# Waits for a count that the engine has already seen are left out of the token layers

## The chip, the cores and the metric

One Trainium2 chip, all eight of its cores. Each core runs the same program on four of the 32 batch entries, and no core talks to another. The time is the device time of the slowest core. Within a core five engines have their own instruction streams: TensorE (PE; its weight loads are listed as PEld), VectorE (DVE), ScalarE (ACT), GpSimd (POOL) and SyncE (SP, which issues the transfers). They meet only through semaphores: an engine adds one to a semaphore when an instruction has finished, and another waits until it has reached a count. The counts only rise.

## The reference

Four layers of cross attention follow each other on `x` (32 x 128 x 512) and a context of the same width, in float32:

```python
# layer 0, over columns: softmax over the 512 columns
A = softmax(Mn^T @ Mm);  x = conv(Wo, Ml @ A^T) + x_c      # Mn, Mm: 1x1 convolutions of instance-normed inputs
# layer 1, 32 query heads on 8 key heads
x = layer_norm(softmax(q @ k^T * scale + mask) @ v @ Wo + bo + x)
# layer 2, 16 heads, context layer-normed first
x = x + tanh(gate) * (softmax(mask(q @ k^T * scale)) @ v @ Wo^T)
# layer 3, 16 heads, keys and values from context and x together, then an MLP of width 2048
out = rms_norm(softmax(mask(q @ k^T / 32)) @ v @ out_w + out_b + x)
y = gelu(out @ mlp_w1 + b1) @ mlp_w2 + b2 + x
```

## The kernel before, in words

The work of layers 0 to 3 up to the MLP is one long loop over slots, written out when the program is built. A tile is 128 queries by 512 scores; there are 16 tiles of layer 0 (numbers -16 to -1) and 80 of the sessions (layer 1 to 3, two groups of two batch entries each). In slot `s` TensorE makes the scores of tile `s` (`column_scores` L813 to L821, or four tiles together in `scores` L846), turns the probabilities of tile `s - 3` (`turn_probs`, L856), weighs values with a finished set of four (`column_weigh` L866, `weigh` L888 and L900), and runs the jobs that the table `PLACED` puts there: projections for queries, keys, values and outputs (`make`; a projection to 32-bit accuracy is `split_product`, three matmuls L72, L73, L74 for each of four chunks) and transposes of activations (L780). Jobs and turned tiles take the three PSUM banks `t_mm0` to `t_mm2` in turn. VectorE takes maxima with the mask (`maxima`: a MEMSET L1173, then L1176), inverts sums (L1183), empties banks and does the norms (L1210 to L1242); ScalarE takes exponentials (L1033), empties other banks (L1017, L975 to L1008) and rounds weights (L156); GpSimd scales probabilities (L1333) and makes the low halves of weights (L165).

The order on each engine is fixed by the tables; only the waits decide when something starts. Each helper names all that it needs. `turn_probs` waits for `scaled` and for `mm_kept` of its bank; `make` waits for the weights (`split_lo_done`), for the banks of all jobs that it reads (`jobs.wait_kept`), and for its own bank; `weigh` waits for four turned tiles and the banks with its values; `exponentials` waits for `max_done` and for the tile that used its slot of the ring before. Many of these counts have been waited for by the same engine a little earlier, or are lower than such a one. The helpers `at_least` (L65), `Jobs.wait_kept` (L110) and `wait_result` pass the engine on. When the program is built, an instruction carries one wait itself, and the others that stand before it become instructions that only wait, with one or two waits each. The wait that an instruction carries is the first that the code names; those behind it stand in the wait-only instructions.

Counted from the built programs, the wait-only instructions are 323 on TensorE, 196 on ScalarE, 175 on VectorE and 11 on GpSimd, 705 in all. The MLP (`Mlp`, from 314 us on) and the streaming of weights (`Stream`) have waits of their own.

Of the kernel before, what the change touches and what calls it, by code (L numbers as in the profile page):

```python
# [60 lines left out]
def as_f32(ap):  # L61
    return ap.bitcast(F32)

# [430 lines left out]
def layers(core, out):  # L494
# [29 lines left out]
    with ExitStack() as stack:  # L524
# [190 lines left out]
        def _(pe):  # L715
            def weight(name):
                return [chunks(t[:, :], DC) for t in core.weight(name)]

            def make_columns(job):
                w, _, b = job  # L720
                to = mm[jobs.bank(job)]
                if w == "V":
                    pe.wait_ge(l0.c_loaded[b], 16)
                    pe.wait_ge(l0.fold_kept, 2)
                else:
                    pe.wait_ge(l0.normed[b][1 if w == "Mn" else 0], 1)
                at_least(pe, mm_kept[jobs.bank(job)], jobs.before(job))
# [7 lines left out]
                if w == "Mm" and b == 0:  # L735
                    pe.wait_ge(core.cols_loaded, 16)
                    pe.matmul(sc[2][:, 0:P], l0.Wl, l0.WoT, start=True, stop=True)
                    pe.matmul(sc[3][:, 0:1], l0.WoT, core.col("bl"), start=True, stop=True).then_inc(l0.folded, 1)
# [3 lines left out]
            def make(job):  # L742
                kind, e = job[0:2]
                to = mm[jobs.bank(job)]
                if kind == "u":
                    part, n = divmod(job[1], 4)
                    pe.wait_ge(stream.lo_done, stream.split_by((f"up{part}", 1)))
                    jobs.wait_kept(pe, mm_kept, [("r", 4, b) for b in range(G)])
                    at_least(pe, mm_kept[jobs.bank(job)], jobs.before(job))
# [6 lines left out]
                if layer != 2 and from_context(job):  # L756
                    pe.wait_ge(stream.lo_done, stream.split_by(("ctx", e)))
                if kind == "q" or kind in "kv" and not from_context(job):
                    jobs.wait_kept(pe, mm_kept, [("x", e, b) for b in range(G)])
                if kind in "kv" and layer == 2:  # L760
                    jobs.wait_kept(pe, mm_kept, [("c", e, b) for b in range(G)])
                if kind == "x" and e >= G:
                    wait_result(pe, e - G, job[2])
                elif kind == "x":
                    pe.wait_ge(o_kept, e * G + job[2] + 1)
                if kind == "r":
                    wait_result(pe, e, job[2])
                if kind == "c":
                    pe.wait_ge(c_normed, (e - 2) * G + job[2] + 1)
                if kind == "o":  # L770
                    pe.wait_ge(o_kept, B + e * G + job[2] + 1)
# [3 lines left out]
                at_least(pe, mm_kept[jobs.bank(job)], jobs.before(job))  # L775
# [12 lines left out]
                elif kind == "v" and layer == 1:  # L788
                    jobs.wait_kept(pe, mm_kept, [("w", e, 0)])
# [15 lines left out]
            def column_scores(t):  # L805
                b, q = column_tile(t)
                made = [("Mn", -1, b), ("Mm", -1, b)]
                at_least(pe, exp_done, nth(t - TOGETHER))
                if q == 0:
                    pe.wait_ge(hi_done, max(rounded.index(job) for job in made) + 1)  # L810
# [5 lines left out]
                if q == 0:  # L816
                    jobs.wait_kept(pe, mm_kept, [("Mm", -1, b)])
                pe.matmul(to, n_hi, m_lo, start=False, stop=False)
                if q == 0:
                    jobs.wait_kept(pe, mm_kept, [("Mn", -1, b)])  # L820
                pe.matmul(to, n_lo, m_hi, start=False, stop=True).then_inc(scored, 1)  # L821

            def scores(first):

                e, layer, _, b, _ = tile(first)
                if first == 0:
                    pe.wait_ge(exp_done, nth(-1))
                if first == FIRST[e]:
                    jobs.wait_kept(pe, mm_kept, [job for job in jobs.names if job[0] in "qk" and job[1] == e])
                at_least(pe, max_done, nth(first - 1))  # L830
# [28 lines left out]
            def column_weigh(first):  # L859
                b, _ = column_tile(first)  # L860
                at_least(pe, o_kept, b)
                jobs.wait_kept(pe, mm_kept, [("V", -1, b)])
                jobs.wait_kept(pe, mm_kept, [("t", t) for t in range(first, first + TOGETHER)])
# [10 lines left out]
            def weigh(first):  # L874
# [6 lines left out]
                jobs.wait_kept(pe, mm_kept, [("t", t) for t in range(first, first + TOGETHER)])  # L881
# [23 lines left out]
            def down_free(pe):  # L905

                jobs.wait_kept(pe, mm_kept, jobs.names)
                pe.wait_ge(o_kept, B + UNITS)

            pe.wait_ge(l0.made, 2)  # L910
            spin("fold")
            pe.wait_ge(l0.w_loaded, 16)
            for s in range(-L0_TILES - 2, SLOTS):
                if s == 2 - L0_TILES:

                    pe.wait_ge(l0.fold_kept, 2)
# [15 lines left out]
            pe.wait_ge(max_done, nth(TILES - 1))  # L932
            jobs.wait_kept(pe, mm_kept, [("r", 5, b) for b in range(G)])
# [3 lines left out]
        def _(act):  # L937
            def keep_columns(job):
                w, _, b = job
                k = jobs.bank(job)  # L940
                act.wait_ge(mm_done, jobs.done(job))
                if w == "V":
                    if b >= G:
                        act.wait_ge(weighed, b - G + 1)
                    act.activation(VT[:, b % G, :, :].rearrange("p k c -> p (k c)"), mm[k][:, :], ACT.Copy).then_inc(mm_kept[k], 1)
                else:
                    if b >= G:
                        act.wait_ge(scored, QT * (b - G + 1))
                    hi, name = (Mn[0], "bn") if w == "Mn" else (Mm[0], "bm")
                    act.activation(hi[:, b % G, :], mm[k][:, :], ACT.Identity, bias=core.col(name)).then_inc(hi_done, 1)  # L950
                if w == "Mn" and b == 0:
                    act.wait_ge(l0.folded, 1)
# [3 lines left out]
            def column_norm(b, w):  # L956

                src, to = l0.sources(w)
                act.wait_ge(l0.shift_ready, sorted(shifts).index((b, w)) + 1)
# [10 lines left out]
            def keep(job):  # L970
                kind, e = job[0:2]
                k = jobs.bank(job)
                if kind == "u":
                    act.wait_ge(mm_done, jobs.done(job))
# [6 lines left out]
                if kind == "q" and e == 1:  # L981
                    act.wait_ge(weighed, together(-1))
                if kind in "xcr":
                    b = job[2]
                    act.wait_ge(mm_done, jobs.done(job))
                    hi = turned_to(job)[0]
                    act.activation(hi[:, :, b * P:(b + 1) * P], mm[k][:, :].rearrange("p (c t) -> p c t", c=DC), ACT.Copy).then_inc(hi_done, 1)  # L987
                elif job in KEPT_BY_ACT:
                    act.wait_ge(mm_done, jobs.done(job))
                    if kind == "w":  # L990
                        act.wait_ge(core.cols_loaded, 16)
                        act.activation(v1_turned[:, e, :], mm[k][:, 0:GP], ACT.Identity, bias=core.col("v1")).then_inc(mm_kept[k], 1)
                        return
                    if kind == "v" and layer == 1:
                        act.wait_ge(pads_cleared, e + 1)
# [472 lines left out]
```

## Time and profile before

| | |
|---|---|
| median of 3 runs | 397.26 us (397.19 to 397.51) |
| the profiled execution | 397.47 us |
| its span on core 3, the slowest | 395.6 us |
| spans of the eight cores | 394.7 to 395.6 us |
| TensorE busy with matmuls | 378.3 us, 96% of the span |
| VectorE / ScalarE / GpSimd busy | 65% / 58% / 60% |
| idle of GpSimd before L1333, for VectorE's reciprocal | 63.9 us |

The profile is of one execution on the slowest core, so its rows add up to that execution's own 397.47 us: a span of 395.6 us and 1.9 us around it. An idle engine costs something only where TensorE then waits for it. Instructions that only wait are not listed in the views of the trace; what they cost is seen in the starts of the instructions behind them. A weight load (PEld) precedes every matmul, and the wait of a job is on its first weight load.

### The profile page before, as it was taken

To read this page: it belongs to the slowest core of one execution; us is meant where nothing else is said; L and a number is where in the kernel's file an instruction comes from. 1 tells how busy PE (TensorE), PEld (TensorE's weight loads), DVE (VectorE), ACT (ScalarE), POOL (GpSimd) and SP (SyncE) were. 2 spreads that over 40 slices of the span, in tenths; PEclk is the share of its full clock that TensorE was granted. 3 is DMA by queue.
4 is the path that set the end of the run, shared out by engine and by line. 5 is a ranking of instruction groups with operands and counts; after the bars stand their busy time and mean duration, and the time that the engine had idled before them with its cause. 6 is when DMAs were issued, how large, how long until landed. Compare 5 with 4: busy or idle time off the path is not lost.

```text
span 395.6 us, 9145 instructions; the slowest of 8 cores (394.7 to 395.6 us)
## 1 busy us (share of the span) xinstructions
PE 378.3 (96%) x3172; PEld 317.5 (80%) x3172; DVE 256.3 (65%) x1029; ACT 230.1 (58%) x762; POOL 236.4 (60%) x221
## 2 busy tenths in 40 slices
PE   8899998799998998999999999989999999999996
PEld 6556786588887997798898889877779998888884
DVE  4888548998989688657434744666784699741202
ACT  3587629999888967759426648667673531201100
POOL 2486875989775538878315438787777766750000
PEclk9899999999999999999999999999999999999999
DMA  7715363223301001533301001130212133400002
GB/s 208 250 35 101 107 160 110 86 77 106 110 10 47 2 2 55 185 110 108 108 0 56 2 2 55 54 108 3 81 54 59 50 108 106 159 2 1 0 14 94
DMA packets 9661, 29.51 MB, mean 75 GB/s; under 512 B 1168, under 2 KB 1552, under 8 KB 9616
## 3 DMA queue, kind: packets, MB, share of 16 engines
q1 hardware_dynamic: 9472, 28.91, 24.0%
q8 instruction: 26, 0.43, 0.4%
q14 instruction: 19, 0.16, 0.1%
q10 hardware_dynamic: 144, 0.02, 0.1%
HBM read 27.87 MB, written 1.05 MB: 73 GB/s over the span
## 4 chain that ended last, share of the span: by engine, by line
PE 82%; DVE 5%; POOL 5%; issue 4%; ACT 2%; DVEq 0%; ACTq 0%; POOLq 0%
PE t_mm L72 15%; PE t_mm L74 14%; PE t_mm L73 14%; PE t_mm L856 9%; PE t_sc L846 4%; PE t_o L866 4%; PE t_sc L72 3%; PE t_sc L73 3%; PE t_sc L74 3%; POOL t_probs L1333 3%; PE t_o L900 3%; POOL w_lo L165 2%; PE t_mm L733 2%; ACT t_probs L1033 2%; PE t_mm L780 2%
## 5 line engine op out<-in xcount | busy, mean ns | idle before, releaser
L1333 POOL TENSOR_TENSOR t_probs<-t_probs,t_recip 128x512 f32<-128x512 f32 x96 | 102.3, 1069 | 64.2 <-DVE t_recip L1183 63.9
L165 POOL TENSOR_TENSOR w_lo<-stage,w_hi 128x512 fp32r<-128x512 f32 x74 | 97.6, 1338 | 25.4 <-DVE w_hi L158 19.9
L1033 ACT ACTIVATE t_probs<-t_masked,t_neg_max 128x128 f32<-128x128 f32 (+1 forms) x256 | 106.1, 419 | 6.5 <-DVE t_neg_max L1176 4.2
L1176 DVE CUSTOM_DVE_ANT_0 t_masked<-t_sc,mask 128x128 f32<-128x128 f32 (+1 forms) x256 | 67.3, 319 | 7.8 <-issue 7.7
L72 PE MATMUL t_mm<-turned_hi,w_hi 128*128 128x256 f32 x240 | 70.8, 295 | 0.8 <-DVE turned_lo L1122 0.7
L74 PE MATMUL t_mm<-turned_hi,w_lo 128*128 128x256 f32 x240 | 67.8, 282 | 0.0
L73 PE MATMUL t_mm<-turned_lo,w_hi 128*128 128x256 f32 x240 | 67.8, 282 | 0.0
L856 PE MATMUL t_mm<-identity,t_probs 128*128 128x128 f32 x384 | 58.1, 278 | 5.1 <-POOL t_probs L1333 4.2
L856 PEld LDWEIGHTS t_mm<-identity,t_probs 128*128 128x128 f32 x384 | 43.3, 141 | 18.2 <-POOL t_probs L1333 8.8
L1017 ACT ACTIVATE t_probsT<-t_mm 128x512 f32<-128x512 f32 x62 | 36.8, 593 | 32.0 <-PE t_mm L856 31.1
L1033 ACT ACTIVATION_READ_ACCUMULATOR t_probs<-t_masked,t_neg_max 128x1 f32 x256 | 49.0, 191 | 0.0
L72 PEld LDWEIGHTS t_mm<-turned_hi,w_hi 128*128 128x128 f32 x240 | 45.8, 191 | 2.6 <-issue 1.2
L73 PEld LDWEIGHTS t_mm<-turned_lo,w_hi 128*128 128x128 f32 x240 | 45.9, 191 | 0.4 <-issue 0.2
L74 PEld LDWEIGHTS t_mm<-turned_hi,w_lo 128*128 128x128 f32 x240 | 45.8, 191 | 0.0
L1190 DVE COPY t_probsT<-t_mm 128x512 f32<-128x512 f32 x34 | 23.0, 676 | 16.0 <-PE t_mm L856 15.9
L453 ACT ACTIVATE t_h<-t_sc,cols 128x256 f32<-128x256 f32 (+1 forms) x16 | 9.2, 576 | 33.3 <-PE t_sc L74 31.1
L158 DVE TENSOR_REDUCE w_hi<-stage 128x512 fp32r<-128x512 f32 x40 | 25.0, 676 | 3.7 <-DMA stage<-in_weights 2.0
L469 DVE CAST t_hT_hi<-t_h 128x512 fp32r<-128x512 f32 x16 | 13.4, 838 | 16.7 <-ACT t_h L453 16.7
L1122 DVE TENSOR_TENSOR turned_lo<-t_mm,turned_hi 128x512 fp32r<-128x512 f32 x20 | 13.5, 689 | 14.9 <-ACT turned_hi L987 14.9
L72 PE MATMUL t_sc<-turned_hi,w_hi 128*128 128x256 f32 (+1 forms) x64 | 21.6, 337 | 0.0
L73 PE MATMUL t_sc<-turned_lo,w_hi 128*128 128x256 f32 (+1 forms) x64 | 21.5, 336 | 0.0
L74 PE MATMUL t_sc<-turned_hi,w_lo 128*128 128x256 f32 (+1 forms) x64 | 21.5, 336 | 0.0
(168 smaller groups left out, 795.7 us busy)
## 6 DMA issues: line engine op xcount, KB each, us to landing
stage<-in_weights SPq DMA_DIRECT2D x37, 512.0 KB, 3.5
stage<-in_ctxT SPq DMA_DIRECT2D x4, 512.0 KB, 3.7
t_rows<-in_rows SPq DMA_DIRECT2D x2, 768.0 KB, 6.1
l_c_sb<-in_ctx SPq DMA_DIRECT2D x4, 256.0 KB, 6.6
x_cur<-in_x SPq DMA_DIRECT2D x4, 256.0 KB, 7.3
t_r<-in_ctx SPq DMA_DIRECT2D x2, 512.0 KB, 6.3
out<-t_probsT SPq DMA_DIRECT2D x3, 256.0 KB, 2.2
t_r<-in_rows SPq DMA_DIRECT2D x1, 512.0 KB, 6.9
```

What stands on the lines that cost most here:

```text
L72: pe.matmul(out, w_hi, m_hi, start=first, stop=False)
L73: pe.matmul(out, w_hi, m_lo, start=False, stop=False)
L74: return pe.matmul(out, w_lo, m_hi, start=False, stop=last)
L158: engine.tensor_reduce(out=hi, in_=source(self.stage(n)).unsqueeze(2), axis=AX.X, op=ALU.max).then_inc(self.hi_done[0], 1)
L165: pool.tensor_tensor(lo, source(self.stage(n)), as_f32(hi), ALU.subtract).then_inc(self.lo_done, 1)
L846: last = pe.matmul(scored_to, w, m, start=True, stop=True)
L856: last = pe.transpose(mm[k][:, n * P:(n + 1) * P], probs[:, t % RING, n * P:(n + 1) * P], identity[:, :])
L1017: act.activation(probsT[:, t % TURNED, :], mm[k][:, :], ACT.Copy).then_inc(mm_kept[k], 1)
L1033: last = act.activation(probs[:, t % RING, cols], masked[:, t % RING, cols], ACT.Exp, scale=-1.0, bias=neg_max[:, t % RING, n:n + 1], accu ...
L1176: last = dve.tensor_tensor_reduce(out=masked[:, t % RING, cols], in0=sc[t % TOGETHER][:, cols], in1=mask, scale=-1.0, scalar=-MASKED, op0= ...
L1190: dve.tensor_copy(probsT[:, t % TURNED, :], mm[k][:, :]).then_inc(mm_kept[k], 1)
L1333: pool.tensor_tensor(p, p, recip[:, t % RING, 0:H].unsqueeze(2).to_broadcast([P, H, BANK // H]), ALU.mult).then_inc(scaled, 1)
```

## The change

Each engine's program gets an object `Once` that remembers, for each semaphore, the highest count the engine has waited for. A wait for that count or a lower one is no longer written. All waits of the token layers on TensorE, ScalarE, VectorE and GpSimd go through it; those of the MLP, of `Stream` and of SyncE do not, and are not remembered either. No computing instruction is added, removed or moved.

In the built program 144 wait-only instructions are left on TensorE (of 323), 32 on ScalarE (of 196), 47 on VectorE (of 175) and 4 on GpSimd (of 11): 478 fewer. Where the first named wait is left out, the next becomes the one that the instruction carries itself.

```diff
+class Once:
+    def __init__(self, engine):
+        self.engine, self.passed = engine, {}
+
+    def wait_ge(self, sem, count):
+        if count > self.passed.get(sem.num, 0):
+            self.passed[sem.num] = count
+            self.engine.wait_ge(sem, count)
...
         def _(pe):
+            pe_once = Once(pe)
...
-                jobs.wait_kept(pe, mm_kept, [("x", e, b) for b in range(G)])
+                jobs.wait_kept(pe_once, mm_kept, [("x", e, b) for b in range(G)])
...
-                    pe.wait_ge(stream.lo_done, stream.split_by((name, 0 if name == "kv1" else 1)))
-                at_least(pe, mm_kept[jobs.bank(job)], jobs.before(job))
+                    pe_once.wait_ge(stream.lo_done, stream.split_by((name, 0 if name == "kv1" else 1)))
+                at_least(pe_once, mm_kept[jobs.bank(job)], jobs.before(job))
...
-                pe.wait_ge(scaled, nth(t))
-                at_least(pe, mm_kept[k], jobs.before(job))
+                pe_once.wait_ge(scaled, nth(t))
+                at_least(pe_once, mm_kept[k], jobs.before(job))
...
-                    at_least(pe, o_kept, B + u)
-                    jobs.wait_kept(pe, mm_kept, [job for job in jobs.names if job[0] == "v" and job[1:3] == (e, 0 if layer == 1 else b)])
-                jobs.wait_kept(pe, mm_kept, [("t", t) for t in range(first, first + TOGETHER)])
+                    at_least(pe_once, o_kept, B + u)
+                    jobs.wait_kept(pe_once, mm_kept, [job for job in jobs.names if job[0] == "v" and job[1:3] == (e, 0 if layer == 1 else b)])
+                jobs.wait_kept(pe_once, mm_kept, [("t", t) for t in range(first, first + TOGETHER)])
...
-                act.wait_ge(max_done, nth(t))
-                act.wait_ge(mm_done, jobs.done(("t", t - RING)))
+                act_once.wait_ge(max_done, nth(t))
+                act_once.wait_ge(mm_done, jobs.done(("t", t - RING)))
...
-                    dve.wait_ge(l0.masks_loaded, 3 * 16)
-                    jobs.wait_made(dve, mm_done, [("Mn", -1, B - 1)])
+                    dve_once.wait_ge(l0.masks_loaded, 3 * 16)
+                    jobs.wait_made(dve_once, mm_done, [("Mn", -1, B - 1)])
...
-                dve.wait_ge(scored, nth(t))
-                dve.wait_ge(exp_done, nth(t - RING))
+                dve_once.wait_ge(scored, nth(t))
+                dve_once.wait_ge(exp_done, nth(t - RING))
...
-                pool.wait_ge(recip_done, nth(t))
+                pool_once.wait_ge(recip_done, nth(t))
```

On TensorE, at the key projection that starts at 128.4 us (`t_mm0` of `turned_hi`, the rounded and transposed context; the names in brackets are semaphores), the program of before reads:

```order
L74 MATMUL t_mm1<-turned_hi,w_lo1 128x256
L856 MATMUL t_mm2<-identity,t_probs 128x128 [waits t_mm_kept2,t_scaled]
L856 MATMUL t_mm2<-identity,t_probs 128x128 x3
L72 MATMUL t_mm0<-turned_hi,w_hi1 128x256 [waits t_mm_kept0,split_lo_done,t_mm_kept1]
L73 MATMUL t_mm0<-turned_lo,w_hi1 128x256
```

And now, at the same place:

```order
L87 MATMUL t_mm1<-turned_hi,w_lo1 128x256
L871 MATMUL t_mm2<-identity,t_probs 128x128 [waits t_mm_kept2,t_scaled]
L871 MATMUL t_mm2<-identity,t_probs 128x128 x3
L85 MATMUL t_mm0<-turned_hi,w_hi1 128x256 [waits t_mm_kept0]
L86 MATMUL t_mm0<-turned_lo,w_hi1 128x256
```

The matmuls stand as they stood. Of three waits of the projection one is left, `t_mm_kept0`, and the weight load now carries it itself; the turned tile keeps its two.

On TensorE, where the values of layer 1 are weighed at 102.1 us (`t_o`, L888), before:

```order
L74 MATMUL t_mm1<-turned_hi,w_lo3 128x256
L888 MATMUL t_o<-t_probsT,t_v0 32x128 [waits t_mm_kept0,t_mm_kept2,t_o_kept]
L888 MATMUL t_o<-t_probsT,t_v0 32x128 x15
L856 MATMUL t_mm2<-identity,t_probs 128x128 [waits t_mm_kept2,t_scaled]
L856 MATMUL t_mm2<-identity,t_probs 128x128 x3
```

And now:

```order
L87 MATMUL t_mm1<-turned_hi,w_lo3 128x256
L903 MATMUL t_o<-t_probsT,t_v0 32x128 x16
L871 MATMUL t_mm2<-identity,t_probs 128x128 [waits t_mm_kept2,t_scaled]
L871 MATMUL t_mm2<-identity,t_probs 128x128 x3
```

Here no wait is left on the first weight load.

On VectorE, the maxima of the first tile of layer 1 at 59.4 us, before:

```order
L1127 TENSOR_SCALAR q0<-t_mm0,cols 128x256 [waits t_mm_done]
L1173 MEMSET t_carrier 128x1 [waits t_scored,t_exp_done,t_mm_done,l0_masks_loaded]
L1176 ISA t_masked,t_neg_max<-t_sc0,mask1 128x128
L1176 ISA t_neg_max 128x1
L1176 ISA t_masked,t_neg_max<-t_sc0,mask1 128x128
```

And now:

```order
L1146 TENSOR_SCALAR q0<-t_mm0,cols 128x256 [waits t_mm_done]
L1192 MEMSET t_carrier 128x1 [waits t_scored]
L1195 ISA t_masked,t_neg_max<-t_sc0,mask1 128x128
L1195 ISA t_neg_max 128x1
L1195 ISA t_masked,t_neg_max<-t_sc0,mask1 128x128
```

Of four waits `t_scored` is left, carried by the MEMSET.

## Rows read from the trace of the kernel before

**Rows 1.** The page's busy times.
```profile
PE 378.3 (96%) x3172; PEld 317.5 (80%) x3172; DVE 256.3 (65%) x1029; ACT 230.1 (58%) x762; POOL 236.4 (60%) x221
```

**Rows 2.** The page's chain that ended last, shares by engine.
```profile
PE 82%; DVE 5%; POOL 5%; issue 4%; ACT 2%; DVEq 0%; ACTq 0%; POOLq 0%
```

**Rows 3.** Timeline, TensorE's weight loads about 204.4: start us, us, engine, line, op.
```profile
204.32 0.19 PEld L74 LDWEIGHTS t_mm<-turned_hi,w_lo 128*128 128x128 f32 x1
204.44 0.19 PEld L72 LDWEIGHTS t_mm<-turned_hi,w_hi 128*128 128x128 f32 x1
204.56 0.19 PEld L73 LDWEIGHTS t_mm<-turned_lo,w_hi 128*128 128x128 f32 x1
```

**Rows 4.** Timeline of ScalarE, 91 to 93 us.
```profile
91.12 0.45 ACT L999 ACTIVATE t_q<-t_mm,cols 128x256 f32<-128x256 f32 x1
91.48 1.14 ACT L156 ACTIVATE w_hi<-stage 128x512 fp32r<-128x512 f32 x2
92.52 0.58 ACT L1017 ACTIVATE t_probsT<-t_mm 128x512 f32<-128x512 f32 x1
93.00 0.39 ACT L1033 ACTIVATE t_probs<-t_masked,t_neg_max 128x128 f32<-128x128 f32 x1
```

**Rows 5.** Timeline, starts released through the instruction's own wait.
```profile
103.03 1.03 POOL L1333 TENSOR_TENSOR t_probs<-t_probs,t_recip 128x512 f32<-128x512 f32 x1
104.11 0.31 PEld L856 LDWEIGHTS t_mm<-identity,t_probs 128*128 128x128 f32 x3 [0.56 <-POOL t_probs L1333]
...
199.80 0.60 PE L856 MATMUL t_mm<-identity,t_probs 128*128 128x128 f32 x4
200.44 0.69 DVE L1190 COPY t_probsT<-t_mm 128x512 f32<-128x512 f32 x1 [0.45 <-PE t_mm L856]
```

**Rows 6.** Timeline, weight loads released through a wait-only instruction, with two releasers.
```profile
72.86 0.19 PEld L72 LDWEIGHTS t_mm<-turned_hi,w_hi 128*128 128x128 f32 x1 [0.15 <-issue]
...
127.62 0.68 DVE L1122 TENSOR_TENSOR turned_lo<-t_mm,turned_hi 128x512 fp32r<-128x512 f32 x1
128.42 0.19 PEld L72 LDWEIGHTS t_mm<-turned_hi,w_hi 128*128 128x128 f32 x1 [0.18 <-ACT q L1001]
...
168.82 0.42 DVE L1129 TENSOR_SCALAR t_q<-t_mm 128x256 f32<-128x256 f32 x1
169.35 0.19 PEld L72 LDWEIGHTS t_mm<-turned_hi,w_hi 128*128 128x128 f32 x1 [0.19 <-issue]
...
272.87 0.19 PEld L72 LDWEIGHTS t_mm<-w_hi,turned_hi 128*128 128x128 f32 x1 [0.21 <-issue]
```

**Rows 7.** Timeline, the first tile of layer 1: scores, then VectorE.
```profile
58.76 0.40 PE L846 MATMUL t_sc<-k,q 32*128 32x128 f32 x8
59.37 0.06 DVE L1173 MEMSET t_carrier<- 128x1 f32 x1 [1.69 <-PE t_sc L846]
```

**Rows 8.** Timeline of TensorE, column scores of two tiles.
```profile
34.32 0.48 PE L813 MATMUL t_sc<-l_Mm_hi,l_Mn_hi 128*128 128x512 f32 x1
34.63 0.39 PE L818 MATMUL t_sc<-l_Mm_lo,l_Mn_hi 128*128 128x512 f32 x1
...
36.59 0.48 PE L813 MATMUL t_sc<-l_Mm_hi,l_Mn_hi 128*128 128x512 f32 x1
36.90 0.40 PE L818 MATMUL t_sc<-l_Mm_lo,l_Mn_hi 128*128 128x512 f32 x1
```

**Rows 9.** Lines 1238 and 1240: duration ns min/median/max; below, timeline at 161 us.
```profile
L1238 DVE SCALAR_TENSOR_TENSOR x_cur<-x_cur,t_mv,t_rows x4: 722/738/1520, 98.5 to 160.3; 128x512 f32<-128x512 f32 x4
L1240 DVE SCALAR_TENSOR_TENSOR x_cur<-x_cur,t_rstd,t_rows x4: 752/1082/1411, 99.2 to 161.1; 128x512 f32<-128x512 f32 x4
...
161.10 0.75 DVE L1240 SCALAR_TENSOR_TENSOR x_cur<-x_cur,t_rstd,t_rows 128x512 f32<-128x512 f32 x1
161.42 1.58 POOL L165 TENSOR_TENSOR w_lo<-stage,w_hi 128x512 fp32r<-128x512 f32 x1 [1.14 <-ACT w_hi L156]
```

**Rows 10.** The chain that ended last, in order of time, 72 to 80 us.
```profile
77.09 2.46 POOL t_probs L1333 x2
```

More of the change, by code:

```diff
@@ L746, in make @@
                     part, n = divmod(job[1], 4)
-                    pe.wait_ge(stream.lo_done, stream.split_by((f"up{part}", 1)))
-                    jobs.wait_kept(pe, mm_kept, [("r", 4, b) for b in range(G)])
-                    at_least(pe, mm_kept[jobs.bank(job)], jobs.before(job))
+                    pe_once.wait_ge(stream.lo_done, stream.split_by((f"up{part}", 1)))
+                    jobs.wait_kept(pe_once, mm_kept, [("r", 4, b) for b in range(G)])
+                    at_least(pe_once, mm_kept[jobs.bank(job)], jobs.before(job))
                     core.project(pe, to[:, 0:GP], weight(f"up{part}"), slice(n * P, (n + 1) * P), xT).then_inc(mm_done, 1)
@@ L807, in column_scores @@
                 made = [("Mn", -1, b), ("Mm", -1, b)]
-                at_least(pe, exp_done, nth(t - TOGETHER))
+                at_least(pe_once, exp_done, nth(t - TOGETHER))
                 if q == 0:
-                    pe.wait_ge(hi_done, max(rounded.index(job) for job in made) + 1)
+                    pe_once.wait_ge(hi_done, max(rounded.index(job) for job in made) + 1)
                 cols = slice(q * P, (q + 1) * P)
@@ L826, in scores @@
                 if first == 0:
-                    pe.wait_ge(exp_done, nth(-1))
+                    pe_once.wait_ge(exp_done, nth(-1))
                 if first == FIRST[e]:
-                    jobs.wait_kept(pe, mm_kept, [job for job in jobs.names if job[0] in "qk" and job[1] == e])
-                at_least(pe, max_done, nth(first - 1))
+                    jobs.wait_kept(pe_once, mm_kept, [job for job in jobs.names if job[0] in "qk" and job[1] == e])
+                at_least(pe_once, max_done, nth(first - 1))
                 tokens = slice(b * P, (b + 1) * P)
@@ L878, in weigh @@
                 if n == 0:
-                    at_least(pe, o_kept, B + u)
-                    jobs.wait_kept(pe, mm_kept, [job for job in jobs.names if job[0] == "v" and job[1:3] == (e, 0 if layer == 1 else b)])
-                jobs.wait_kept(pe, mm_kept, [("t", t) for t in range(first, first + TOGETHER)])
+                    at_least(pe_once, o_kept, B + u)
+                    jobs.wait_kept(pe_once, mm_kept, [job for job in jobs.names if job[0] == "v" and job[1:3] == (e, 0 if layer == 1 else b)])
+                jobs.wait_kept(pe_once, mm_kept, [("t", t) for t in range(first, first + TOGETHER)])
                 if layer == 1:
@@ L931, in _ @@
                         make(job)
-            pe.wait_ge(max_done, nth(TILES - 1))
-            jobs.wait_kept(pe, mm_kept, [("r", 5, b) for b in range(G)])
+            pe_once.wait_ge(max_done, nth(TILES - 1))
+            jobs.wait_kept(pe_once, mm_kept, [("r", 5, b) for b in range(G)])
             mlp.tensor(pe, down_free)
@@ L973, in keep @@
                 if kind == "u":
-                    act.wait_ge(mm_done, jobs.done(job))
+                    act_once.wait_ge(mm_done, jobs.done(job))
                     act.activation(core.up_early[:, e, :], mm[k][:, 0:GP], ACT.Identity, bias=core.col("up", e)).then_inc(mm_kept[k], 1)
@@ L981, in keep @@
                 if kind == "q" and e == 1:
-                    act.wait_ge(weighed, together(-1))
+                    act_once.wait_ge(weighed, together(-1))
                 if kind in "xcr":
                     b = job[2]
-                    act.wait_ge(mm_done, jobs.done(job))
+                    act_once.wait_ge(mm_done, jobs.done(job))
                     hi = turned_to(job)[0]
@@ L1067, in _ @@
                         if reader:
-                            act.wait_ge(mm_done, jobs.done(reader))
+                            act_once.wait_ge(mm_done, jobs.done(reader))
                         stream.make_hi(act, name)
-            jobs.wait_kept(act, mm_kept, [("u", f) for f in range(mlp.EARLY)])
+            jobs.wait_kept(act_once, mm_kept, [("u", f) for f in range(mlp.EARLY)])
             mlp.scalar(act)
@@ L1124, in keep @@
                 elif kind == "q":
-                    dve.wait_ge(mm_done, jobs.done(job))
+                    dve_once.wait_ge(mm_done, jobs.done(job))
                     if layer == 1:
@@ L1202, in finish @@
                 x = x_of(e, b)
-                dve.wait_ge(mm_done, jobs.done(job))
+                dve_once.wait_ge(mm_done, jobs.done(job))
                 if layer == 2:
@@ L1224, in finish @@
                                              op1=ALU.add, accum_out=mv[:, 0:1]).then_inc(mm_kept[k], 1)
-                    dve.wait_ge(mm_kept[k], jobs.kept(job))
+                    dve_once.wait_ge(mm_kept[k], jobs.kept(job))
                     dve.tensor_scalar(veps[:, :], mv[:, 0:1], 1.0 / D, EPS[3], ALU.mult, ALU.add).then_inc(y_var_ready, 1)
```

191 lines of the change are left out of this document (97 added, 94 removed).

## The prediction, made before the changed kernel ran

> **What bounds the kernel now.** I read the page's busy times first. TensorE is busy for 378.3 of 395.6 us, 96% of the span; VectorE, ScalarE and GpSimd have a third or more of theirs free [rows 1]. Then the chain of work that ended last: 82% of it is TensorE's own matmuls, 12% lies on VectorE, GpSimd and ScalarE, and 4% is "issue", time for which the view shows no releaser [rows 2]. So the stream of matmuls sets the end, broken by short stretches in which TensorE waits for one of the others. A left out wait can bring something in two ways: if the engine's pace was held up by the instruction that carried it, or if it stood between the last releaser and the start of an instruction that the path goes through. The timeline is read for both.
>
> **The pace of a busy engine.** The matmuls of a projection follow each other every 0.12 us. At 204.44 us a job begins whose first weight load has four waits in the program of before, three of them in wait-only instructions. The weight loads stand at 204.32, 204.44 and 204.56: the same 0.12 us into the job as inside it [rows 3]. A held up stream would show a gap there. ScalarE tells the same: L1017 has a second wait ahead of it, and starts at 92.52, 0.10 us before the 91.48 + 1.14 = 92.62 at which the work before it ends; L1033 with its second wait starts at 93.00, 0.10 before 93.10. The rounding L156, which has none ahead of it there, starts at 91.48, 0.09 before 91.12 + 0.45 = 91.57 [rows 4]. The overlap is one and the same. Wait-only instructions are passed while earlier work still runs, and of the 478 nearly all are of this kind. I price them at nothing; the work in front of them is the cover. If the cover were gone, each would cost what the next part finds, 0.07 us.
>
> The Trainium skill speaks against that price. Perfetto Trace Analysis, in the section on sequencer-only instructions, has the sequencer free to fetch the next instruction only when the one before it has been carried out and its update sent, whereas an instruction of an engine goes into a queue and waits there. Were every one of the 179 left out on TensorE exposed in that way, the saving at 0.07 us each would be 12.5 us, for a time of about 384.7 us. The rows around 204.44 us show that it isn't so where the queue is full, and the sum goes by them.
>
> **The exposed waits on TensorE.** First what a release costs when the instruction carries the wait itself. GpSimd's scaling ends at 103.03 + 1.03 = 104.06, and the weight load starts at 104.11: 0.05 us. TensorE's turned tile ends at 199.80 + 0.60 = 200.40, and VectorE's copy starts at 200.44: 0.04 us [rows 5]. Now the places where the last wait to be met sits in a wait-only instruction. VectorE ends at 127.62 + 0.68 = 128.30, the weight load starts at 128.42: 0.12 us. VectorE ends at 168.82 + 0.42 = 169.24, the load starts at 169.35: 0.11 us [rows 6]. The difference is 0.07 us. At 128.42 three waits become one, and that one is the wait that is met last, now carried by the load; the same holds at seven places, 72.86, 126.30, 128.42, 162.46, 165.79, 169.35 and 272.87 us, the first and the last of which stand in [rows 6]. At two more, 299.98 and 308.79 us, most of the delay is covered by the transposes before, which leaves 0.00 to 0.07 us each.
> - Seven times 0.07 is 0.49 us. The one at 72.86 is off the path, because what TensorE waits for next comes from GpSimd, whose two scalings run from 77.09 to 79.55 and follow from ScalarE and GpSimd work that this load does not release [rows 10]. Six remain, 0.42 us.
> - The last two: I take 0.06 us together, bounds 0 and 0.14.
> - Where TensorE waits longest (turned values of layer 1, some banks at layer starts), the wait met last stays in a wait-only instruction after the change too, since the first one named is a different one. Nothing is gained there.
>
> **The exposed wait on VectorE.** At the first tile of layer 1 the scores end at 58.76 + 0.40 = 59.16 and the MEMSET starts at 59.37, 0.21 us later [rows 7], behind four waits. Afterwards it carries the only one left. By the copy of [rows 5] it should then start after 0.04 us: 0.17 us, and the chain runs through these maxima to the turned values that TensorE waits for. Bounds: 0.10 (a MEMSET may take longer to start than a copy; no row has the case) and 0.17. The later MEMSETs with a left out wait start while VectorE is still in the work before, and gain nothing. Of ScalarE's and GpSimd's none has its left out wait right ahead of a late start.
>
> **The sum.** 0.42 + 0.06 + 0.17 = 0.65 us. Between 165 us and the end the path is on TensorE, so a matmul that starts earlier hands its gain on, and I keep it whole. 397.47 - 0.65 = 396.8 us for the profiled execution, which was 0.2 above the median of the runs; against 397.26 the forecast is **396.6 us**, 0.16% less. Its own bounds: 0.10 + 6 x 0.04 = 0.34 us if a release saves only 0.04, and 0.17 + 0.49 + 0.14 = 0.80 if all are on the path: 396.4 to 396.9 us, with 0.2 us more on both sides for the runs. About 0.2% (0.8 us) is what a measurement of this kernel can tell from no change.
>
> **The rivals.**
> - *Nothing is left of it.* The next wait takes each gain back: TensorE arrives earlier at a bank or a tile that VectorE or GpSimd hands over no earlier. For: 12% of the chain lies on the other engines. Against: their work is itself released by TensorE. 397.2 us.
> - *Loads without any wait are pulled ahead.* At some thirteen jobs (102.1 us is one) the first weight load has no wait left at all, and at these it now starts together with its matmul and about 0.1 us late. If a wait, though long met, is what kept it from overlapping, 13 x 0.1 = 1.3 us more go: 397.26 - 0.65 - 1.3 = 395.3 us. TensorE: Matmul & The Clock Gate, in the section on the step-by-step phases, lets weight loads be pulled ahead of matmuls where the rows of the array don't conflict, and would give this if the wait were what stopped them. Against: in the column scores the load of L818 has no wait at 34.63 us and has a long met one at 36.90, and its matmul follows L813's by 0.31 us both times [rows 8].
> - *A collision goes away.* L1240 takes 0.75 us alone and up to 1.41 beside a GpSimd operation [rows 9]. If the shift of the engines frees one on the path, 0.66 us more go: 395.9 us.
> - *A collision comes, and the kernel is slower.* The norm at 160 to 162 us is on the path (L1238, then L1240) and ran nearly free, with L1240 from 161.10 to 161.85 and GpSimd's L165 from 161.42. If GpSimd gets there first, L1240 goes from 0.75 to 1.41 and L1238 from 0.75 to 1.52, and the norm about 119.6 us may lengthen by the latter's 0.80 too [rows 9]: 0.66 + 0.77 + 0.80 = 2.2 us. It decides once GpSimd starts 0.32 us earlier against VectorE; with one of the two norms alone the loss is eaten by the gain. 397.26 - 0.65 + 2.2 = 398.8 us. SBUF — State Buffer, in its section on the two sides, calls the port pair of VectorE and GpSimd an exclusive lock that the first to start holds; that trace rows show 1.41 beside 0.75 agrees. Against: a shift of 0.1 to 0.2 us is less than the 0.32.
> - *The change doesn't do what it says.* 478 wait-only instructions fewer in the built program speak against it; no chance of its own.
>
> **How the numbers follow.** Forecast 0.55, nothing left 0.15, pulled ahead 0.12, collision gone 0.10, collision come 0.08. Faster by over 0.2% is below 396.47 us: the two faster rivals and a quarter of the forecast's own 0.55, 0.36. Slower is the last rival, 0.08. The rest, 0.56, is within 0.2%. The range reaches from the edge of the pulled-ahead case to somewhat above no change, 395.5 to 397.6 us; the forecast's own is 396.2 to 397.1.
>
> **What would show each step.** In the trace of after: the weight loads of projections still 0.12 us apart at job starts; at 128.4 and 169.3 us a release of 0.05 instead of 0.12; the MEMSET of the first tile 0.04 us after the scores; TensorE's busy time the same, its idle time less by 0.6 us. A saving of over 1 us would say that waits which looked covered weren't, and the starts of L888 and L900 behind L846 would then be closer. A longer L1238 or L1240 would show the collision. Wrong would be the forecast above all if the gaps at those seven places are closed and the span is the same, since then the path did not lie there.

## The result, and the profile after

The changed kernel takes 396.58 us (median of 17 runs), the one before 397.27 us (17 runs on the same chip). The ratio of their runs is 0.9983, with an interval of 0.9976 to 0.999: 0.17% less, against a forecast of 0.16%. The built program has 478 instructions fewer.

The page's busy times and the shares of its chain, after; they answer to [rows 1, 2].
```profile
PE 375.7 (95%) x3172; PEld 315.9 (80%) x3172; DVE 255.8 (65%) x1029; ACT 229.6 (58%) x762; POOL 236.4 (60%) x221
...
PE 78%; DVE 7%; POOL 5%; ACT 5%; issue 4%; DVEq 0%
```
The numbers of matmuls and of operations are the same. The page is of core 1, that of before was of core 3, so a busy time is not to be subtracted from the other. Part of what the spans differ by is no part of the change either: the first 21 us, while the operands land, were 0.83 us shorter on core 3 and 0.10 us longer on core 4. The spans of cores 0, 1 and 3:
```profile
core 0: 394.5 us, clock 0.999
core 1: 394.7 us, clock 0.999
...
core 3: 393.7 us, clock 0.999
```
From here on I read the time between the same two matmuls in both kernels, on the same core. "From 57 us on" means from the first matmul of layer 1 (57.98 us in the kernel before and 57.17 us in the changed one, on core 3). From there to the last matmul the changed kernel takes 0.65, 0.65, 0.77, 0.63, 0.67, 0.50 and 0.68 us less on cores 1 to 7. Core 0 shows 0.21, with one step of 0.49 at 258 to 266 us that no other core has: a collision of VectorE and GpSimd, which the rivals below come back to. The median is 0.65 us, the forecast's sum. Its parts are not those of the forecast, as the table shows (us, median of the undisturbed cores, against the one profile of the kernel before; stretches that are left out, 170 to 258 us among them, changed by 0.02 or less). In the runs of the experiments some cores, and in some stretches TensorE, ran at a lower granted clock; stretches and cores so disturbed are left out, and where no ratio is given too few undisturbed runs were left for one.

| stretch, us of before | after | ten places | the rest | TensorE only | VectorE only |
|---|---|---|---|---|---|
| 57 to 61.5 | -0.13 | -0.13 | 0.00 | 0.00 | -0.13 |
| 61.5 to 70 | -0.03 | -0.03 | 0.00 | 0.00 | -0.02 |
| 80 to 100 | -0.08 | 0.00 | -0.07 | -0.01 | -0.07 |
| 100 to 130 | -0.13 | -0.05 | -0.05 | -0.06 | -0.09 |
| 155 to 170 | -0.10 | -0.10 | 0.03 | -0.10 | 0.00 |
| 266 to 280 | -0.05 | -0.05 | 0.02 | -0.05 | 0.02 |
| 280 to 295 | -0.09 | 0.00 | -0.09 | -0.01 | -0.09 |
| 295 to 310 | -0.06 | -0.06 | 0.00 | -0.06 | 0.00 |

Now the steps that the prediction named, in the timeline of core 3 of the changed kernel (start us, us, engine, line, op). The last three rows are a busy stream, and the middle one of them is the job start of [rows 3]:
```profile
126.49 0.68 DVE L1141 TENSOR_TENSOR turned_lo<-t_mm,turned_hi 128x512 fp32r<-128x512 f32 x1
...
127.22 0.19 PEld L85 LDWEIGHTS t_mm<-turned_hi,w_hi 128*128 128x128 f32 x1
...
167.57 0.42 DVE L1148 TENSOR_SCALAR t_q<-t_mm 128x256 f32<-128x256 f32 x1
...
167.84 0.28 PE L87 MATMUL t_mm<-turned_hi,w_lo 128*128 128x256 f32 x1
...
168.04 0.19 PEld L85 LDWEIGHTS t_mm<-turned_hi,w_hi 128*128 128x128 f32 x1
168.04 0.38 PE L85 MATMUL t_mm<-turned_hi,w_hi 128*128 128x256 f32 x1
...
168.27 0.28 PE L86 MATMUL t_mm<-turned_lo,w_hi 128*128 128x256 f32 x1
...
202.99 0.19 PEld L87 LDWEIGHTS t_mm<-turned_hi,w_lo 128*128 128x128 f32 x1
203.11 0.19 PEld L85 LDWEIGHTS t_mm<-turned_hi,w_hi 128*128 128x128 f32 x1
203.23 0.19 PEld L86 LDWEIGHTS t_mm<-turned_lo,w_hi 128*128 128x128 f32 x1
```
The loads of the busy stream still stand 0.12 us apart, with one wait where the middle one had four. The loads that were released through a wait-only instruction now come 127.22 - 127.17 = 0.05 us and 168.04 - 167.99 = 0.05 us after VectorE's end, where [rows 6] had 0.12 and 0.11. Both are as forecast. What is new is the row at 168.27: the second matmul of the job follows the first by 0.23 us. Before, at the same place:
```profile
169.09 0.28 PE L74 MATMUL t_mm<-turned_hi,w_lo 128*128 128x256 f32 x1
...
169.38 0.36 PE L72 MATMUL t_mm<-turned_hi,w_hi 128*128 128x256 f32 x1
...
169.58 0.28 PE L73 MATMUL t_mm<-turned_lo,w_hi 128*128 128x256 f32 x1
```
There it was 0.20. So the first matmul came 0.09 us earlier (0.20 us after the last matmul of the job before, where it had been 0.29), and 0.03 of it was gone with the second. This give-back of 0.03 stands at nearly every place on TensorE and every core.

These rows also show where the time had been. The late matmul at 169.38 stands right behind the end of the one before it (169.09 + 0.28 = 169.37), so TensorE counted as busy while it lost 0.09 us. From the first scores of layer 1 to the end, TensorE's busy time fell by 0.39 us and its idle time by 0.26 us (medians of cores 1 to 7). The prediction had expected the same busy time and all of the gain in the idle time.

The first tile of layer 1, after, which answers to [rows 7]:
```profile
57.17 1.17 PE L861 MATMUL t_sc<-k,q 32*128 32x128 f32 x32
...
58.37 0.29 DVE L1195 CUSTOM_DVE_ANT_0 t_masked<-t_sc,mask 128x128 f32<-128x128 f32 x1 [1.50 <-issue]
...
58.97 0.60 ACT L1034 ACTIVATE t_probsT<-t_mm 128x512 f32<-128x512 f32 x1 [1.09 <-PE t_mm L871]
...
59.46 0.39 ACT L1050 ACTIVATE t_probs<-t_masked,t_neg_max 128x128 f32<-128x128 f32 x1
```
and the same VectorE and ScalarE work before:
```profile
59.42 0.29 DVE L1176 CUSTOM_DVE_ANT_0 t_masked<-t_sc,mask 128x128 f32<-128x128 f32 x1
...
59.78 0.60 ACT L1017 ACTIVATE t_probsT<-t_mm 128x512 f32<-128x512 f32 x1 [1.09 <-PE t_mm L856]
...
60.39 0.40 ACT L1033 ACTIVATE t_probs<-t_masked,t_neg_max 128x128 f32<-128x128 f32 x1
```
The scores end at 58.34, and VectorE's masking starts 0.03 us later; before it was 59.42 - 59.16 = 0.26. That is 0.23 us won on VectorE, more than the 0.17 of the forecast. (The MEMSET starts at 58.40 us, 0.05 after the scores, where 0.04 was forecast.) But ScalarE's exponential, which needs these maxima, gains only 0.12: before, it started 0.61 us after ScalarE's own copy of a turned tile began (60.39 against 59.78), later than that copy alone asks for. Now it starts 0.49 us after (59.46 against 58.97), which is the usual overlap of 0.11 with the work ahead of it. The copy on ScalarE is what comes last there now. At the turned values of layer 1 (62.77 us before) TensorE starts 0.13 us earlier.

### The profile page after: what moved, and what is told of

Read it like the earlier page. It is cut to its first block, busy times and chain, and to the rows that moved or that the text cites. A ratio compares the mean times of both kernels' runs of the same rounds, so it can differ in the third digit from the quotient of the medians.

```text
span 394.7 us, 8667 instructions; the slowest of 8 cores (393.7 to 394.7 us)
## 1 busy us (share of the span) xinstructions
PE 375.7 (95%) x3172; PEld 315.9 (80%) x3172; DVE 255.8 (65%) x1029; ACT 229.6 (58%) x762; POOL 236.4 (60%) x221
## 3 DMA queue, kind: packets, MB, share of 16 engines
HBM read 27.87 MB, written 1.05 MB: 73 GB/s over the span
## 4 chain that ended last, share of the span: by engine, by line
PE 78%; DVE 7%; POOL 5%; ACT 5%; issue 4%; DVEq 0%
PE t_mm L85 15%; PE t_mm L87 14%; PE t_mm L86 14%; PE t_mm L871 9%; PE t_sc L861 4%; PE t_o L881 4%; PE t_sc L85 3%; PE t_sc L86 3%; PE t_sc L87 3%; PE t_o L915 3%; POOL t_probs L1354 2%; ACT t_probs L1050 2%; POOL w_lo L178 2%; PE t_mm L795 2%; DVE t_masked L1195 1%
```

## The experiments

Every kernel keeps the order of the work and changes only which waits are written. The steps are read against the one profile of the kernel before, which was not taken beside them.

**The ten places and the rest.** Repeats are left out only at the nine TensorE jobs and the first tile of the forecast, or everywhere but there.
```
-        if count > self.passed.get(sem.num, 0):
+        if not (again and self.here == self.inside):
```


> The kernel before, with repeated waits left out at ten places alone: the nine jobs of TensorE at 72.9, 126.3, 128.4, 162.5, 165.8, 169.4, 272.9, 300.0 and 308.8 us, and VectorE's maxima of the first tile of layer 1 at 59.4 us. 16 wait-only instructions fewer instead of 478. Theory (only a wait that stands right ahead of a late start costs anything): nearly the whole gain of the change, 0.5 to 0.65 us less than before. Rival A (many small gains all over): under 0.15 us less. Rival B (the gain is at the start of the program, where transfers land, and not in the waits): same as before, within 0.2 us, from 57 us on.

> The complement: repeated waits left out everywhere but at those ten places, 462 wait-only instructions fewer. Theory: at most 0.15 us less than before from 57 us on; that much because the trace of after shows small steps at 92.4, 125.0 and 288.7 us that the forecast did not name. Rival A: 0.5 us less or more.

Measured: 398.81 us, ratio 1.0004 (0.9995 to 1.0012), and 398.63 us, ratio 0.9998 (0.999 to 1.0007), with 398.91 us for the kernel before. The times tell neither from no change. The stretches do (table above): the ten places bring 0.42 us. The rest brings 0.21 us in three stretches, 80 to 100, 100 to 130 and 280 to 295 us, and gives 0.05 of it back at 155 to 170 and 266 to 280 us, which leaves 0.16 (0.12 to 0.29 on the eight cores). Together that is 0.58 of the 0.65. So about a quarter of the gain comes from waits that I had priced at nothing.

**By engine.** The class is used on TensorE alone, on VectorE alone, or on ScalarE and GpSimd; the others write each wait as before.
```
-            act_once = Once(act)
+            act_once = Every(act)
```


> Repeated waits left out on TensorE alone (179 wait-only instructions fewer). Theory: the nine places of TensorE without the maxima of VectorE, 0.35 to 0.5 us less than before from 57 us on. Rival (the waits of the other engines delay what TensorE waits for): under 0.2 us less.

> Repeated waits left out on VectorE alone (128 fewer). Theory: the first tile's maxima, 0.13 to 0.17 us, and the queries emptied at 91.7 us, whose wait was met last in a wait-only instruction, perhaps 0.07 more: 0.13 to 0.25 us less than before from 57 us on. Rival: the change's 0.65 us is mostly VectorE's, over 0.4 us less.

> Repeated waits left out on ScalarE and GpSimd alone (171 wait-only instructions fewer). Theory: nothing, within 0.05 us of before from 57 us on, since each is passed while the engine is still in earlier work. Rival: 171 instructions at a sequencer's price of a few tens of ns each, of which the chain carries some: 0.3 us less or more.

Measured: TensorE alone 398.60 us, ratio 0.9999 (0.999 to 1.0008), VectorE alone 398.47 us, 0.9996 (0.9981 to 1.001). By stretch TensorE's 179 bring 0.29 us, VectorE's 128 bring 0.37 (0.31 to 0.46 on the four undisturbed cores). Those of ScalarE and GpSimd, 171 together, bring nothing: -0.02, 0.03, 0.13 and 0.03 us on four cores, that is the same or a little more. The parts add up to 0.66. VectorE's 0.37 is 0.2 more than its first tile accounts for: the gain outside the forecast's places is VectorE's.

**Three times the waits.** Every wait of the token layers is written three times on TensorE (728 more wait-only instructions), or on ScalarE and VectorE (997 more).
```
+        self.engine.wait_ge(sem, count)
+        self.engine.wait_ge(sem, count)
```


> The kernel before with every wait of the token layers on TensorE made three times: 1051 wait-only instructions instead of 323, nothing else changed. Theory: repeats behind a long met wait are covered by the queue of matmuls, and only the some thirty late starts pay, each for one or two more instructions of about 0.05 to 0.1 us: 1.5 to 4 us more than before. Rival (each wait-only instruction holds the stream up): 728 at 0.05 to 0.11 us, 36 us or more.

> The kernel before with every wait of the token layers on ScalarE and VectorE made three times: 631 and 737 wait-only instructions instead of 196 and 175. Theory: in a busy stretch they are passed beside earlier work; at late starts each costs 0.02 to 0.06 us, and the chain crosses these engines some forty times: 1 to 4 us more. Rival: nothing at all, within 0.3 us.

Measured on TensorE: 5.9 and 5.95 us more from 57 us on, on the two undisturbed cores, and 1.2 us more between 30 and 57 us. That is 0.008 us for each added one, over the upper end of what I expected, and far from a price for all of them (spans 402.4 and 401.6 us, clock 1.000, on cores 2 and 3). Where the time lies, timeline of core 3; the load at 172.54 is that of 169.35 in [rows 6]; the load at 207.82 is the job start of [rows 3] and now has twelve waits, in six wait-only instructions and its own:
```profile
171.80 0.41 DVE L1170 TENSOR_SCALAR t_q<-t_mm 128x256 f32<-128x256 f32 x1
...
172.54 0.19 PEld L107 LDWEIGHTS t_mm<-turned_hi,w_hi 128*128 128x128 f32 x1 [0.21 <-issue]
...
207.70 0.19 PEld L109 LDWEIGHTS t_mm<-turned_hi,w_lo 128*128 128x128 f32 x1
207.82 0.19 PEld L107 LDWEIGHTS t_mm<-turned_hi,w_hi 128*128 128x128 f32 x1
207.94 0.19 PEld L108 LDWEIGHTS t_mm<-turned_lo,w_hi 128*128 128x128 f32 x1
```
Around the job start the stream keeps its 0.12 us. At the exposed place the load comes 172.54 - 172.21 = 0.33 us after VectorE's end. That is three points of one line: 0.05 with no wait-only instruction between, 0.11 with one as before, 0.33 with three, so that each further one costs (0.33 - 0.11) / 2 = 0.11 us where it is exposed. Of the other six places of the forecast on core 3, three show the same 0.33 and one 0.42; the two where five wait-only instructions stand between show 0.49 and 0.58. On core 2 the 45 steps of more than 0.05 us, up and down, sum to 7.5 us of the 7.1 from 30 us on; between them the stream keeps its pace.

On ScalarE and VectorE the loss was 8.6 and 8.7 us, twice the upper end of what I expected. The largest parts are 1.8 us in 155 to 170 and 1.3 in 100 to 130, two stretches in which VectorE normalises. But not all of it is the price of waits. The second piece of the norm at 160 us (L1240 before, L1281 here) takes 1.55 us instead of 0.75, timeline of core 2:
```profile
168.45 3.06 POOL L200 TENSOR_TENSOR w_lo<-stage,w_hi 128x512 fp32r<-128x512 f32 x2 [1.03 <-ACT w_hi L191]
...
168.80 1.55 DVE L1281 SCALAR_TENSOR_TENSOR x_cur<-x_cur,t_rstd,t_rows 128x512 f32<-128x512 f32 x1
```
GpSimd starts 0.35 us ahead of VectorE here, where it had started 0.32 us behind in [rows 9]. This is the collision that the prediction named as a rival, come with the shift that it asked for, on six of the eight cores; 0.8 of the 1.8 us is its.

**VectorE's places.** Here is what the stretches 100 to 130 and 280 to 295 us have in common. At tile 75 before:
```profile
283.77 0.15 DVE L1226 TENSOR_SCALAR t_veps<-t_mv 128x1 f32<-128x1 f32 x1
283.88 0.06 DVE L1173 MEMSET t_carrier<- 128x1 f32 x1
283.93 0.42 DVE L1176 CUSTOM_DVE_ANT_0 t_masked<-t_sc,mask 128x256 f32<-128x256 f32 x1
```
and in the changed kernel:
```profile
282.38 0.15 DVE L1245 TENSOR_SCALAR t_veps<-t_mv 128x1 f32<-128x1 f32 x1
282.46 0.42 DVE L1195 CUSTOM_DVE_ANT_0 t_masked<-t_sc,mask 128x256 f32<-128x256 f32 x1
282.48 0.06 DVE L1192 MEMSET t_carrier<- 128x1 f32 x1
```
From the start of the last piece of the norm to the start of the masking it was 0.16 us and is 0.08. VectorE was never idle in either, but the pieces of a norm each wait for VectorE's own last result. My reading is that it therefore had nothing queued ahead, so that the wait-only instruction behind them showed. The experiment below shows that this instruction is what costs the 0.08 us; that the empty queue is why, is argued. Tile 23 is the other one; before, and after:
```profile
118.50 0.15 DVE L1219 TENSOR_SCALAR t_veps<-t_mv 128x1 f32<-128x1 f32 x1
118.65 0.29 DVE L1176 CUSTOM_DVE_ANT_0 t_masked<-t_sc,mask 128x128 f32<-128x128 f32 x1
```
```profile
117.44 0.15 DVE L1238 TENSOR_SCALAR t_veps<-t_mv 128x1 f32<-128x1 f32 x1
117.52 0.28 DVE L1195 CUSTOM_DVE_ANT_0 t_masked<-t_sc,mask 128x128 f32<-128x128 f32 x1
```
0.15 and 0.08 us. TensorE got that 6 us later, where it waits for VectorE's copy of a turned tile; before, and after:
```profile
124.93 0.31 PEld L780 LDWEIGHTS t_mm<-identity,t_r 128*128 128x128 f32 x3 [0.73 <-issue]
```
```profile
123.80 0.31 PEld L795 LDWEIGHTS t_mm<-identity,t_r 128*128 128x128 f32 x3 [0.65 <-issue]
```
The last two kernels leave out the repeats at these places alone (six wait-only instructions), and at these and the forecast's nine on TensorE (twenty).
```
+DVE_AT = {0, 23, 75, ("q", 1)}
...
+                dve_once.here = t in DVE_AT
```


> Repeats are left out on VectorE alone, and there only at the first tile of layer 1, at the emptying of session 1's queries (91.74 us before) and at the maxima of tiles 23 and 75 (118.61 and 283.88 us before): six wait-only instructions fewer, the other 472 stay. If VectorE's share of the gain lies in these: 57 to 61.5 us 0.13 to 0.15 less, 80 to 100 us 0.07 less, 100 to 130 us 0.05 to 0.08 less, 280 to 295 us 0.085 less, together 0.33 to 0.38, the same as leaving out all of VectorE's 128. Rival, that it is the thinner queue as a whole that lets VectorE run ahead: the first stretch alone, 0.13 to 0.15, and the others within 0.02 of before.

> The same six of VectorE's and the 14 of TensorE at the forecast's nine places: twenty wait-only instructions fewer of 478. If the gain is that of the places: 0.29 of TensorE's and 0.36 of VectorE's, 0.6 to 0.7 us from 57 us on, as the whole change, and ratio to before 0.9984. Rival, that the other 458 carry a part: 0.45 us or less, ratio 0.9989 or nearer to 1.

Measured for VectorE's six: 0.26 and 0.33 us less from 57 us on; the runs give 0.9989 (0.9972 to 1.0006). By stretch: 57 to 61.5 us 0.13, 80 to 100 us 0.09, 280 to 295 us 0.09 less, as expected. In its timeline (core 4) the step at tile 75 is that of the changed kernel, although all but six of the repeated waits are written:
```profile
283.02 0.15 DVE L1272 TENSOR_SCALAR t_veps<-t_mv 128x1 f32<-128x1 f32 x1
283.10 0.42 DVE L1222 CUSTOM_DVE_ANT_0 t_masked<-t_sc,mask 128x256 f32<-128x256 f32 x1
```
In 100 to 130 us it had nothing at the end, where 0.05 to 0.08 was expected: the step of 0.076 at 124.96 is there on both cores, but at 103.2 us 0.08 to 0.10 is given back, where the changed kernel gives back 0.03. With TensorE's nine added, twenty of the 478, cores 6 and 7 take 0.47 and 0.58 us less from 57 us on, where the changed kernel has 0.50 and 0.68 on the same two cores, and 0.67 and 0.72 when it was run beside them. So twenty waits carry some 0.5 of the 0.65 to 0.7 us. The other 458 carry about 0.1 (0.03 to 0.2), part of it at 103.2 us. The measured gain lies between the 0.6 to 0.7 and the rival's 0.45.

**The changed kernel again, and one more step.** First it alone; then with the wait that clears last written first, and so carried by the load, at eleven jobs where a wait-only instruction still released the load. (The third expectation says "written last" and speaks of repeats brought back. Its edit is that of the first one: the wait is named first, and the built program has as many wait-only instructions as the changed kernel.)
```
+                if t in LATE_TILES:
+                    at_least(pe_once, mm_kept[k], jobs.before(job))
                 pe_once.wait_ge(scaled, nth(t))
```


> The changed kernel, and at eleven places of TensorE (six turned tiles, at 96, 103, 128, 165, 223 and 296 us, and five jobs, at 62, 85, 92, 125 and 296 us) the wait that is met last is named first, so that the weight load carries it and the wait-only instruction ahead of it holds the one met long before. No instruction more or fewer. Theory: 0.07 us at each place that the path goes through, 0.3 to 0.7 us less than the changed kernel. Rival (the number of wait-only instructions counts, not which wait they hold): same as the changed kernel within 0.1 us.

> The changed kernel again, unaltered, beside the two that follow, on one chip with the kernel before. Of the forecast's sum: ratio to before 0.9984 (0.65 us of 397.3). If the first result was chance between chips: 1.0000. In the profile the matmuls between 57 us and the last should span 0.5 to 0.8 us less than before on an undisturbed core.

> The changed kernel, with the wait that clears last written last ahead of eleven of the jobs whose first weight load was still released by a wait-only instruction. If those late starts bound the kernel: eleven by 0.07 us is 0.8 us less than the changed kernel, ratio to before 0.9965. If most of them are given back by the next late operand, as the undisturbed cores of its first look showed (0.10 to 0.17 us less than the changed kernel): ratio 0.9981. If the repeats that it brings back on TensorE's queue cost anything there: not under the changed kernel's ratio.

Measured for the changed kernel: 0.67 and 0.72 us less from 57 us on; the first result was no chance of one profile. With the last wait carried: 0.75 and 0.94 the first time, 0.67 to 0.87 on six cores the second. Core by core that is up to 0.17 us better than the changed kernel, mostly about 0.1, of the 0.8 that eleven times 0.07 would be. The gains are there (0.22 instead of 0.13 at 57 to 61.5 us, 0.17 to 0.23 instead of 0.08 at 80 to 100 us) and are lost again by the next stretch (0.06 lost at 61.5 to 70, where the changed kernel gains 0.03, and at 100 to 130 all but 0.02 of its 0.13). No run tells its time from that of the changed kernel.

## Why the prediction was right, and where it wasn't

- *Covered waits cost nothing: right in the full stream.* The 0.12 us at job starts stayed with one wait, with four and with twelve, and the long busy stretch from 170 to 258 us did not change. The rule of the Trainium skill that the prediction weighed (Perfetto Trace Analysis, on sequencer-only instructions: the sequencer is held until the instruction is done) shows where nothing seems to be queued ahead, as at 172.54 us with its 0.33. What it says is of the sequencer; in a full stream the rows show no loss for the engine. The 12.5 us, which needed every one of TensorE's waits exposed, did not come.
- *A release costs 0.05 us by the own wait, 0.11 to 0.12 through a wait-only one: right*, at 127.22 and 168.04 us.
- *TensorE's places, 0.48 us: too large.* They gave 0.29. Each load came earlier as forecast, but the second matmul gave back 0.03 us. The pair at 126 and 128 us lost 0.05 more at the transposes between them and gave 0.06 instead of 0.14; the three at 162 to 169 us gave 0.10 instead of 0.21; 272.87 gave 0.05 instead of 0.07. The two small ones gave 0.06 as forecast. The term that was mis-sized is six times 0.07; the lower bound of 0.04 for a place was nearer. That 72.86 us is off the path was right, though the 0.12 us there were gone sooner than it said, at the next turned tile that GpSimd released (75.43 us). That TensorE's busy time would stay the same was wrong: more than half of the gain lies in it, as said above.
- *The first tile, 0.17 us: 0.13, and 0.16 by 64 us.* VectorE won 0.23, and ScalarE's copy then came last. The prediction did not ask what stood ahead of the exponential on ScalarE.
- *"The later MEMSETs ... gain nothing": wrong*, and 91.74 us was not named at all. 0.21 us came from VectorE: at the norms' ends (tiles 23 and 75), and at 80 to 100 us. The step taken was: the engine is busy until the instruction starts, so the wait is covered. At these places it did not hold: there the instructions ahead wait for VectorE's own results. For 80 to 100 us one thing stays open: in the changed kernel VectorE is 0.07 us ahead already at 86.6 us, inside the context's norm, and with the six places alone it gets the same 0.07 at 91.7 us. Either is enough; which one bore it in the changed kernel was not separated.
- *The sum, 0.65 us*, came out since two misses of 0.2 us each cancelled: less on TensorE, more on VectorE. That the total came out is luck, and it does not confirm its terms.
- *The rivals.* Nothing left: no. Pulled-ahead loads: no. At every job whose first load has no wait left, its matmul stands as far behind the one before it as in the kernel before, within 0.01 us (core 3). At the job about 102.1 us, whose first load has no wait left, the load starts together with its matmul and 0.21 us behind the last matmul before it, in the kernel before and in the changed one:
```profile
101.85 0.28 PE L74 MATMUL t_mm<-turned_hi,w_lo 128*128 128x256 f32 x1
102.06 0.27 PEld L888 LDWEIGHTS t_o<-t_probsT,t_v 128*32 128x32 f32 x12
```
```profile
100.83 0.28 PE L87 MATMUL t_mm<-turned_hi,w_lo 128*128 128x256 f32 x1
101.04 0.37 PEld L903 LDWEIGHTS t_o<-t_probsT,t_v 128*32 128x32 f32 x15
```
The collisions: none went. The norm at 160 us that the prediction named kept its durations on all cores; the two lines of [rows 9] after, on core 3:
```profile
L1257 DVE SCALAR_TENSOR_TENSOR x_cur<-x_cur,t_mv,t_rows x4: 723/738/1520, 97.4 to 159.1; 128x512 f32<-128x512 f32 x4
L1259 DVE SCALAR_TENSOR_TENSOR x_cur<-x_cur,t_rstd,t_rows x4: 750/1081/1411, 98.2 to 159.9; 128x512 f32<-128x512 f32 x4
```
But on core 0 of the changed kernel a collision did come, at a norm of layer 3 that the prediction had not named. Timeline of core 0:
```profile
257.02 2.00 DVE L1242 CUSTOM_DVE_ANT_0 t_mm<-t_r 128x512 f32<-128x512 f32 x1
257.41 1.05 POOL L1354 TENSOR_TENSOR t_probs<-t_probs,t_recip 128x512 f32<-128x512 f32 x1
...
259.94 1.52 DVE L1261 SCALAR_TENSOR_TENSOR t_r<-t_r,t_rstd,t_rows 128x512 f32<-128x512 f32 x1 [0.20 <-POOL t_rstd L1372]
```
and of core 3:
```profile
257.02 0.99 DVE L1242 CUSTOM_DVE_ANT_0 t_mm<-t_r 128x512 f32<-128x512 f32 x1
257.41 1.49 POOL L1354 TENSOR_TENSOR t_probs<-t_probs,t_recip 128x512 f32<-128x512 f32 x1
...
259.63 0.73 DVE L1261 SCALAR_TENSOR_TENSOR t_r<-t_r,t_rstd,t_rows 128x512 f32<-128x512 f32 x1
```
Both pairs start at the same hundredth. On core 3 GpSimd is held up, on core 0 VectorE, by 1.0 us, and its norm then falls behind GpSimd's next scaling and takes 1.52 us. That is the step of 0.49 us on TensorE. The run did not show it, since core 0 was not the slowest. The kernel with only "the rest" left out has the same on core 2, and none of the eight cores of the kernel before has it. Whether the change makes it likelier stays open.

## What to carry to other kernels

Look for redundant waits not by number but by place: ahead of an instruction that starts late, and behind a chain in which an engine waits for its own results; twenty of 478 did most of the work here. Of each gain ask what stood second, on every engine down the chain: here it took back 0.2 of TensorE's forecast 0.48 us. And let the wait that is met last be the one that the instruction carries, though at eleven more places this was worth some 0.1 us in all. Check the parts as well as the total: two misses of 0.2 us gave a total that looked right.

## What the runs showed of the hardware

- A first weight load that is released by its own wait starts in the same 0.01 us as its matmul (168.04 us), and the second matmul then follows after 0.23 us; after a load released through a wait-only instruction the matmul starts 0.03 later (169.35 and 169.38 us in the kernel before), and the second follows after 0.20.
- At an exposed start the first wait-only instruction costs 0.06 us (0.11 against 0.05) and each of two further ones 0.11 (0.33). Six of them in a full stream cost nothing that the trace shows (207.82 us).
- An engine can show no idle time at all and still be held up by a wait: 0.16 against 0.08 us between two starts on VectorE, with the tile operation starting 0.01 us after the one before ends in the first case and 0.07 us before it ends in the second.
- Which of VectorE and GpSimd is held up where they collide does not follow from their starts: with both starts the same to 0.01 us it was GpSimd on core 3 (1.49 instead of 1.05 us) and VectorE on core 0 (2.00 instead of 0.99).
